# Keys of batches 2 and 3 turned inside batches 0 and 1, with their rope products on GpSimd

**Profiler page.** How to read it: one execution, slowest core, us unless ns; L and a number is a source line. 1 busy time by engine, 2 the same in 40 slices (tenths; PEclk the granted TensorE clock), 3 DMA queues, 4 the chain that set the end, 5 groups by cost and what they waited for, 6 DMA issues and landing times.

```text
span 265.7 us, 4286 instructions; the slowest of 8 cores (260.5 to 265.7 us)
## 1 busy us (share of the span) xinstructions
PE 244.7 (92%) x1683; PEld 139.4 (52%) x1683; DVE 166.7 (63%) x264; ACT 124.3 (47%) x246; POOL 101.5 (38%) x67
## 2 busy tenths in 40 slices
PE   6579999999998999989999999999998799879995
PEld 2467654544443444434444655655786397454553
DVE  0107688866659979686796476968754535464354
ACT  1014452475448735676345485554543364351431
POOL 9000202029992699817999620000006003201423
PEclk9999999999999999999999999999999999997999
DMA  6999699687000100007980000000000000000001
GB/s 166 215 308 285 209 311 263 136 286 248 0 4 0 33 0 0 2 0 232 314 302 2 0 0 4 0 2 1 0 2 0 0 2 0 0 2 0 0 1 39
DMA packets 8379, 22.40 MB, mean 84 GB/s; under 512 B 2384, under 2 KB 3928, under 8 KB 7720
## 3 DMA queue, kind: packets, MB, share of 16 engines
q1 hardware_dynamic: 8360, 22.14, 28.4%
HBM read 19.48 MB, written 0.26 MB: 74 GB/s over the span
## 4 chain that ended last, share of the span: by engine, by line
PE 73%; POOL 8%; ACT 5%; DMA 5%; DVE 4%; issue 3%; SPq 1%; POOLq 0%; ACTq 0%; DVEq 0%
PE v_bank L1494 9%; PE s_bank L1473 7%; POOL shared L693 7%; PE s_bank L1479 6%; DMA shared<-in_qk 5%; PE v_bank L1508 4%; PE m_bank L1443 4%; PE m_bank L1760 3%; PE m_bank L1446 2%; PE w_bank L1539 2%; PE m_bank L1365 1%; PE m_bank L1664 1%; PE m_bank L1351 1%; PE w_bank L1528 1%; PE w_bank L1388 1%
## 5 line engine op out<-in xcount | busy, mean ns | idle before, releaser
L1030 DVE TENSOR_REDUCE maxes<-m_bank 128x1 f32<-128x801 f32 (+1 forms) x64 | 61.8, 987 | 25.2 <-PE m_bank L1443 21.7
L693 POOL TENSOR_TENSOR shared<-shared 128x1024 f32<-128x1024 f32 x24 | 57.1, 2379 | 33.2 <-ACT shared L825 30.3
L825 ACT ACTIVATE shared<-s_bank 128x512 f32<-128x512 f32 (+1 forms) x78 | 45.2, 597 | 40.0 <-PE s_bank L1479 39.8
L1473 PE MATMUL s_bank<-q_both,keys 128*64 128x512 f16 (+1 forms) x200 | 40.3, 384 | 3.2 <-ACT shared L825 2.7
L1494 PE MATMUL v_bank<-shared,kv_area 128*64 128x512 f32 (+1 forms) x156 | 40.1, 593 | 0.0
L1479 PE MATMUL s_bank<-q_shift,keys 65*64 65x512 f16 (+1 forms) x200 | 39.9, 381 | 0.0
L706 POOL TENSOR_TENSOR x_res<-x_res,turned_area 128x256 f32<-128x256 f32 x4 | 3.8, 951 | 82.0 <-DVE queries_area L204 82.0
L1473 PEld LDWEIGHTS s_bank<-q_both,keys 128*64 128x64 f16 (+1 forms) x200 | 11.6, 109 | 27.2 <-issue 11.8
L1443 PE MATMUL m_bank<-keys,q_both 128*64 128x512 f16 x192 | 24.4, 334 | 0.0
L1082 DVE TENSOR_TENSOR shared<-shared 128x512 f32<-128x512 f32 (+1 forms) x24 | 16.5, 689 | 6.6 <-ACT shared L827 5.6
L1479 PEld LDWEIGHTS s_bank<-q_shift,keys 65*64 65x64 f16 (+1 forms) x200 | 11.7, 109 | 13.8 <-issue 11.4
(11 more groups left out here) (307 smaller groups left out, 389.4 us busy)
## 6 DMA issues: line engine op xcount, KB each, us to landing
wo<-in_wo SPq DMA_DIRECT2D x2, 2048.0 KB, 10.1
shared<-in_qk SPq DMA_DIRECT2D x4, 576.0 KB, 9.9
shared<-in_wq SPq DMA_DIRECT2D x4, 512.0 KB, 14.8
rope<-in_w SPq DMA_DIRECT2D x2, 1024.0 KB, 10.4
rope<-in_experts SPq DMA_DIRECT2D x1, 2048.0 KB, 17.0
rope<-in_ctx SPq DMA_DIRECT2D x4, 384.0 KB
q_both<-q_hi SPq DMA_DIRECT2D x8, 128.0 KB, 6.7
keys<-keys SPq DMA_DIRECT2D x4, 200.1 KB, 2.7
```

The costliest lines, as they stand in the source:

```text
L693: pool.tensor_tensor(sums[b % 2][:, :, :], before[:, :, :], probs[k % RING][:, :, :], ALU.add).then_inc(sum_added[b % 2], 1)
L825: act.activation(probs[k % RING][0:rows(t), half, :], s_bank[u % 2][0:rows(t), :], ACT.Exp).then_inc(exp_done, 1)
L1030: dve.tensor_reduce(maxes[:, g, part:part + 1], m_bank[k][:, 0:end - first], AX.X, ALU.max).then_inc(max_taken, 1)
L1473: pe.matmul(part, k_both[b][:, keys_at], unit_queries(q_both, b, u), start=True, stop=False)
```

**Timings so far.**

- median of 3 runs: 265.06 us (264.31 to 265.68)
- the profiled execution: 267.51 us
- span of the slowest core in it: 265.7 us
- spans of the 8 cores: 260.5 to 265.7 us
- TensorE matmuls busy: 244.7 us (92%)
- VectorE busy: 166.7 us (63%)
- ScalarE busy: 124.3 us (47%)
- GpSimd busy: 101.5 us (38%)

**Task.**

```
kv_rope = kv_c * cos + rotate_half(kv_c) * sin        # kv_c: 1601 x 64 per batch
q_r     = einsum(bshq, hqr -> bhsr)(q_big, W_qr)      # 16 heads, 64 rows
k_r     = einsum(bld, hdr -> bhlr)(kv_rope, W_kr)
scores  = einsum(bhsr, bhlr -> bhsl)(q_r, k_r)
attn    = softmax(scores, axis=-1)                    # over the 1601 keys
ctx_c   = einsum(bhsl, bld -> bhsd)(attn, kv_rope)
```

**Change tried.** The rope products of batches 2 and 3 go from VectorE to GpSimd, which makes them and the rope sums ahead of its adds of batch 0; the low halves of batch 2 also stand ahead of these adds, and those of batch 3 behind them. ScalarE makes the high halves after units 6 and 8 of batch 0. The transposes and the copies are split in two parts, of 8 and 5 key tiles, and both parts go through one bank (the one that also holds the sums of the exponentials) after units 18 and 21 of batches 0 and 1. The counts that others wait for follow.

```diff
@@ -49,7 +49,8 @@
 SUMS_U = 9
 OUT_U = 23
 SHIFT_U = 24
-KEY_HIGH_U = 21
+KEY_HIGH_U = (6, 8)
+TURN_U = (18, 21)
 
 LAST_BATCH_U, LAST_HOLD_U = 1, (2, 15)
 LAST_LAG = 2
@@ -129,6 +130,11 @@
     if b < B - 1:
         return q[:, FILLS * half:FILLS * half + FILLS, b, :, :].rearrange("p g a s -> p g (a s)")
     return q.rearrange("p (e g) b a s -> p e g b (a s)", e=2)[:, :, FILLS // 2 * half:FILLS // 2 * half + FILLS // 2, b, :]
+
+
+def turned_parts(n, part=1):
+
+    return n + 1 if n < 2 else 2 * n - 1 + part
 
 
 def held_cols(n):
@@ -515,7 +521,7 @@
         JOBS = 12
         JOB_BANK = (M0, M0 + 1, M1, M1 + 1, M0, M0 + 1, S1, V, S1, V, S1, V)
         FILL_BANK = (W, S0, W, S0)
-        KEY_BANKS = ((V, S1), (S0, W), (M0, M0 + 1), (M0, M0 + 1))
+        KEY_BANKS = ((V, S1), (S0, W), (W, W), (W, W))
         TILE_BANKS = (bank[0:4], bank[4:8])
         EXPERT_BANK = (2, 3, 1)
         LAST_BANK = ((2, 3), (1, 3))
@@ -565,6 +571,14 @@
 
             return [(bank[KEY_BANKS[n][0]].bitcast(F16), range(0, KEY_SPLIT)), (bank[KEY_BANKS[n][1]].bitcast(F16), range(KEY_SPLIT, KT))]
 
+        def rope_products(engine, n):
+
+            engine.wait_ge(raw_in[n], 16 * 2)
+            if n > 0:
+                engine.wait_ge(rope_done, n)
+            engine.tensor_tensor(products.rearrange("p t k (d r) -> p t k d r", r=2), raw[n].unsqueeze(2).broadcast_to([P, KT, 2, DC]).rearrange("p t k (d r) -> p t k d r", r=2),
+                                 turns.unsqueeze(4).broadcast_to([P, KT, 2, DC // 2, 2]), ALU.mult).then_inc(products_made, 1)
+
         def rope_sum(engine, n):
 
             halves = "p t (e d) -> p t e d"
@@ -602,7 +616,7 @@
             def place_keys(n):
 
 
-                sp.wait_ge(keys_copied, n + 1)
+                sp.wait_ge(keys_copied, turned_parts(n))
                 sp.dma_start(k_one[n][0:DC, 0:L], k_both[n][DC:P, 0:L]).then_inc(keys_placed, 16)
 
             for n in range(4):
@@ -656,7 +670,7 @@
                     sp.wait_ge(score_ready, UNITS)
                     sp.dma_start(pair_v, a["pair_v"]).then_inc(pair_v_in, 16)
 
-                    sp.wait_ge(keys_turned, B)
+                    sp.wait_ge(keys_turned, turned_parts(B - 1))
                     for name, dst in LATE.items():
                         if name != "x_wo":
                             sp.dma_start(dst, a[name]).then_inc(late_in, 16)
@@ -691,9 +705,8 @@
                         pool.wait_ge(sum_added[b % 2], ADDS * (b // 2) + k - 1)
                     before = probs[0] if k == 1 else sums[b % 2]
                     pool.tensor_tensor(sums[b % 2][:, :, :], before[:, :, :], probs[k % RING][:, :, :], ALU.add).then_inc(sum_added[b % 2], 1)
-                if b < 2:
-                    rope_sum(pool, b + 2)
-                    key_lows(pool, b + 2)
+                if b == 0:
+                    key_lows(pool, 3)
 
             def add_row(stage, t):
 
@@ -739,6 +752,10 @@
             pool.wait_ge(rest_made, 2)
             rope_sum(pool, 1)
             key_lows(pool, 1)
+            for n in range(2, B):
+                rope_products(pool, n)
+                rope_sum(pool, n)
+            key_lows(pool, 2)
             for b in range(B - 1):
                 add_probs(b)
             sum_heads()
@@ -774,13 +791,15 @@
                 act.wait_ge(to_query_turned, n + 1)
                 act.activation(to_query_of(n), bank[JOB_BANK[TO_QUERY + n]].rearrange("p (c m) -> p c m", c=2), ACT.Copy).then_inc(to_query_copied, 1)
 
-            def copy_keys(n):
-
-                act.wait_ge(keys_turned, n + 1)
-                for src, tiles in key_tiles(n):
+            def copy_keys(n, parts=(0, 1)):
+
+                for part in parts:
+                    act.wait_ge(keys_turned, turned_parts(n, part))
+                    src, tiles = key_tiles(n)[part]
                     width = min(L, P * tiles[-1] + P) - P * tiles[0]
                     last = act.activation(k_both[n][:, P * tiles[0]:P * tiles[0] + width], src[:, 0:width], ACT.Copy)
-                last.then_inc(keys_copied, 1)
+                    if part == 1 or n >= 2:
+                        last.then_inc(keys_copied, 1)
 
             def query_copy(n):
 
@@ -827,8 +846,10 @@
                         act.activation(last_probs(u)[0:rows(t)], s_bank[u % 2][0:rows(t), :].rearrange("p (e c) -> p e c", e=2), ACT.Exp).then_inc(exp_done, 1)
                     if 0 < b < B - 1 and u == HOLD_U:
                         hold(b - 1)
-                    if b < 2 and u == KEY_HIGH_U:
-                        key_highs(b + 2)
+                    if b == 0 and u in KEY_HIGH_U:
+                        key_highs(2 + KEY_HIGH_U.index(u))
+                    if b + 2 < B and u in TURN_U:
+                        copy_keys(b + 2, (TURN_U.index(u),))
                     if b + 1 < B and u == SHIFT_U:
                         shift_copy(b + 1)
                     if b == B - 2 and u == UNITS - 1:
@@ -992,22 +1013,12 @@
             join(0)
             for b in range(B):
                 exps(b)
-                if b + 2 < B:
-                    copy_keys(b + 2)
             for piece, *of in LATER:
                 if piece in PIECES:
                     PIECES[piece](*of)
 
         @block.vector
         def _(dve):
-            def rope_products(n):
-
-                dve.wait_ge(raw_in[n], 16 * 2)
-                if n > 0:
-                    dve.wait_ge(rope_done, n)
-                dve.tensor_tensor(products.rearrange("p t k (d r) -> p t k d r", r=2), raw[n].unsqueeze(2).broadcast_to([P, KT, 2, DC]).rearrange("p t k (d r) -> p t k d r", r=2),
-                                  turns.unsqueeze(4).broadcast_to([P, KT, 2, DC // 2, 2]), ALU.mult).then_inc(products_made, 1)
-
             def copy_to_query(n):
 
                 dve.wait_ge(to_query_turned, n + 1)
@@ -1285,10 +1296,10 @@
             layernorm_rows(dve, steps, x_tiles, [y_first[:, t, :] for t in range(GT)], mv[:, :, :], root[:, :]).then_inc(rows_ready, 1)
 
             dve.wait_ge(turns_in, 16)
-            rope_products(0)
+            rope_products(dve, 0)
             rope_sum(dve, 0)
             key_lows(dve, 0)
-            rope_products(1)
+            rope_products(dve, 1)
             copy_to_query(0)
             copy_to_query(1)
             query_lows(0)
@@ -1297,7 +1308,6 @@
                     query_lows(1 + LOWS_MAX.index(i))
                 take_max(0, i)
             shift(0)
-            rope_products(2)
             join(0)
             for b in range(B - 1):
                 for i in range(MAXES):
@@ -1310,8 +1320,6 @@
                 if b == 2:
                     add_out(0)
                     norm_stats("att0", 0)
-                if b == 0:
-                    rope_products(3)
                 for k in range(POOL_ADDS + 1, ADDS):
                     add_probs(b, k)
                 if b == 2:
@@ -1401,11 +1409,17 @@
                         last = pe.matmul(bank[JOB_BANK[TO_OUT + n]][both_rows(e), D * i:D * i + D], wkv[:, h, :], wo[:, h, :], start=True, stop=True)
                 last.then_inc(job_ready, 1)
 
-            def turn_keys(n):
-
+            def turn_keys(n, parts=(0, 1)):
 
                 pe.wait_ge(key_low, n + 1)
-                for dst, tiles in key_tiles(n):
+                if n >= 2:
+
+                    pe.wait_ge(joined_copied, 1)
+                    if n > 2:
+                        pe.wait_ge(norm_done, n - 2)
+                    if parts == (1,):
+                        pe.wait_ge(keys_copied, turned_parts(n, 0))
+                for dst, tiles in [key_tiles(n)[part] for part in parts]:
                     for t in tiles:
                         at = P * (t - tiles[0])
                         last = pe.transpose(dst[:, at:at + P], k_split[n][:, t, :, :].rearrange("p a d -> p (a d)"), ident16[:, :])
@@ -1417,7 +1431,7 @@
                 first, end = KEY_HALVES[part]
                 if i == 0:
 
-                    pe.wait_ge(keys_copied, n + 1)
+                    pe.wait_ge(keys_copied, turned_parts(n))
                     pe.wait_ge(to_query_copied, 2)
                     if n > 0:
 
@@ -1836,6 +1850,8 @@
                             values(b, t)
                         if u == SUMS_U and b > 0:
                             add_keys(b - 1)
+                    if b + 2 < B and u in TURN_U:
+                        turn_keys(b + 2, (TURN_U.index(u),))
                     if b == 2 and u == OUT_U:
                         project_out(0, 1)
                     if not final and u == SHIFT_U:
@@ -1844,10 +1860,6 @@
                         for piece, *of in EARLY.get(u, ()):
                             if piece in PIECES:
                                 PIECES[piece](*of)
-                if b + 2 < B:
-
-                    pe.wait_ge(max_taken, MAXES * (b + 2))
-                    turn_keys(b + 2)
             for v in range(UNITS - LAST_LAG, UNITS):
                 last_values(v)
             add_keys(B)
```

**Effect.** Change in run time: +1.4%.

| | before | after |
|---|---|---|
| median of 4 runs each | 265.37 us (264.31 to 266.19) | 268.97 us (268.19 to 269.43) |
| ratio | | 1.0135, 95% interval 1.0087 to 1.0183 |
| the profiled execution | 267.51 us | 268.53 us |
| spans of the 8 cores in it | 260.5 to 265.7 us | 263.6 to 266.7 us |
| batch 0 | 28.2 us | 29.4 us |

The change made the kernel slower. The last three lines are the best ruler: each is the time from one making of the shift of the scores (VectorE's neg_max reduction) to the next. Batches 0 and 2, and batch 1 before, agree on all eight cores within 0.1 us, while the starts of batch 0 differ by up to 3.5 us from core to core. Batch 0 is 1.2 us longer, batch 2 is 1.85 us shorter, and batch 1 is 3.5 to 5.1 us longer.

A forecast was written before the change was run, and what follows sets the result against it. TensorE, with hardly an idle moment inside batches 0 and 1, was taken as the bound, so only its stalls could be won: about 1.1 us at each of two batch changes, 2.2 us, giving 263.0 us, range 261.6 to 265.3.

The forecast's parts named there:

- The step that failed: Batch change: GpSimd's sums end about 83, VectorE's four take 5.20 us to 88.2, about 1.2 us sooner than before.
- Each batch change: At batches 0 to 1 and 1 to 2: about 1.1 us won of TensorE's 1.15 us wait for a score bank.
- GpSimd's rope products: In batch 0 on GpSimd: about 4 us each, from 1.95 us for half the elements, done before unit 8.
- the transposes cost no more in mid-batch than at its end: Among the scores of units 18 and 21: the 13 transposes keep their 0.90 us, so nothing is counted for them.
- The size of the gain: Over the two batch changes: about 1.1 us at each, 2.2 us in all.
- The strongest way to the other side: Late products stall ScalarE in units 6 to 8, sums end 3 us later, maxima hold TensorE: about 266.5 us; slower 0.12.

**Why the prediction was wrong.**

**Main cause.** The prediction was 263.0 us, faster; the kernel became slower, 268.97 us against 265.37, because one term was missing from it: what GpSimd and VectorE cost each other when they run side by side. The change lets GpSimd's eight sums of batch 0 end at 82.4 us instead of 77.8. VectorE's own four sums continue them, and now wait for the eighth; so they begin together with whatever GpSimd does next. VectorE's sums then run beside GpSimd twice: the first beside the low halves of batch 3, which the change leaves directly behind GpSimd's sums (2.72 us instead of 1.24), the last beside GpSimd's first sum of batch 1 (3.19 us). The four take 8.66 us instead of 5.20, TensorE stands for 2.90 us at the third piece of the next maxima, and then runs 3.3 us at a granted clock of 0.53. Batch 1 (the time from one making of the shift of the scores to the next) went from 32.4 to 36.2 us on the slowest core. With nothing but the low halves of batch 3 moved to the middle of batch 1, the four sums took 5.2 us, though the first still waited for GpSimd's eighth, the stall was gone, batch 1 took 31.5 us, and the kernel was 0.6% faster than before (ratio 0.9943, 0.9904 to 0.9982) where the change is 1.35% slower.

**The step that failed.** The prediction let VectorE's four sums begin at about 83 us, when GpSimd's are done, and take the 5.20 us that they took before, so that VectorE would be free at 88.2, early enough for the next maxima. The start was right to half a microsecond (82.45), but the sums took 8.66 us, and VectorE was free at 91.1. The 5.20 us came from a batch change at which GpSimd stood idle beside VectorE's sums (84.17 to 89.37) until 88.72, when the last of them was under way. The trace before had the warning. These are rows of its timeline (start, us, engine, line, operation):

```profile
52.71 1.89 DVE L1008 TENSOR_TENSOR rope<-rope 128x1664 f32<-128x1664 f32 x1
...
80.73 1.76 POOL L580 TENSOR_TENSOR rope<-kv_area,rope 128x832 f16<-128x832 f32 x1 [1.01 <-ACT rope L770]
...
88.72 20.41 POOL L693 TENSOR_TENSOR shared<-shared 128x1024 f32<-128x1024 f32 x8 [6.23 <-ACT shared L825]
```

VectorE's rope products took 1.89 us at 52.71, with GpSimd idle; the same operation for the next batch, begun at 80.90 beside GpSimd's low halves, took 3.34 us. The prediction read only the second, and only as the time until which VectorE was held.

**How the loss divides.** Batch 1 took 36.2 us on the slowest core and 31.5 us without the collision, 4.7 us between them (up to 6.0 us on other cores, where the low clock lasted longer). The stall is 2.9 of it. With the stall filled by 13 matmuls whose result nobody uses, batch 1 took 34.5 us at a full clock, so the low clock is the other 36.2 - 34.5 = 1.7. Of the stall, about 1 us is the first meeting (TensorE waited 0.94 us when GpSimd's sums of batch 1 were held until VectorE was done) and 2 us the second. The second came only through the first: with the low halves moved away VectorE's last sum had begun before GpSimd's sums of batch 1 did.

**What was right.** Each batch change gained about what was forecast: at both, TensorE's wait of 1.15 us for the copies of the new keys became 0.25 (0.9 us won, 1.1 forecast), and batch 2 went from 32.2 to 30.4 us, a part of which is the transposes that left it for batch 1. GpSimd's rope products were in time: 3.35 us each against an estimate of 4, the second sum of products over at 54.2 us, before unit 6. That the transposes cost no more in mid-batch than at its end was nearly right: from the first matmul to the next of another kind the 13 took 0.83 us at the batch end and 0.93 us in two parts, but batch 0, into which they came, grew by 1.2 us.

**The size of the gain.** From batches 0 to 2 at a full clock, without the collision: 29.4 + 31.5 + 30.4 = 91.3 us against 28.2 + 32.4 + 32.2 = 92.8, so 1.5 us won where the prediction counted 2.2. The two waits gave 1.8 us; the transposes took back about 0.3 (an estimate from these sums). The measured 0.6% of the run with the low halves moved away (0.0057 x 268.9 = 1.5 us) agrees, though its interval, 0.2 to 1.0%, is wide. Without the collision the kernel would thus have taken about 263.9 us, an estimate (265.37 - 1.5), near the 263.0 forecast.

**The named risk.** The strongest way to the other side that the prediction named was late rope products, ScalarE held in units 6 to 8, and maxima that hold TensorE: 266.5 us. The last link is what happened; its cause was another, so it was named by luck. The products were not late, and ScalarE waited in those units for nothing but TensorE's scores, 0.3 us at most: only the collision made VectorE's sums end late. The low clock behind the stall had no place in that forecast either.

**What to carry to other kernels.**

When work moves from VectorE to GpSimd, ask not only when each will be done but what the two will do at the same moment. A duration taken from the trace may hold only for the neighbour it had there; the same operation at two places of one trace (1.89 and 3.34 us here) shows the price of the neighbour. Where one engine's work waits for the end of another's, the two meet by construction, and what stands next in the other's queue runs beside it. And a stall on TensorE should be priced with the clock that follows it: here 2.9 us of standing still cost 4.6.

**What the runs showed of the hardware that was not expected.**

Two-input sums on VectorE (128 x 1024, 32 bit) took 1.24 us alone, and 2.70 to 3.19 us when GpSimd had begun an instruction of its own shortly before; VectorE's maxima from PSUM took 0.99 us with GpSimd busy and with GpSimd idle alike. The first comer lost nothing: the low halves that VectorE met took 1.77 us, as elsewhere. GpSimd waits in its turn: in the change its second sum of batch 1, begun at 90.17 while VectorE's last sum ran until 91.11, took 3.15 us where 2.36 is usual. The Trainium skill, page SBUF — State Buffer, section "Who interferes with whom", says that the order of issue decides who blocks, and of a reduction on trn2 that it never contends; both agree with these numbers.

A stall of TensorE of 0.94 us, in the run in which GpSimd's sums of batch 1 were held until VectorE was done, left the granted clock at 1.00 (87.5 to 92 us of that run); the one of 2.9 us in the change was followed by a stretch at 0.53. The Trainium skill, page TensorE: Matmul & The Clock Gate, section "What's actually happening", names the two levels, 1.2 GHz for an idle array and 2.4 GHz for a busy one; the stretches at 0.53 and 1.00 agree.

In the series in which the kernel before took 268.89 us the granted clock also stood at a level between the two. From the run with the low halves of batch 3 moved to the middle of batch 1 (core 0, batch 2; length, busy time of TensorE's matmuls, weight loads, VectorE, ScalarE, GpSimd, then the granted clock, DMA share and GB/s):

```profile
120.00:124.00 4.00, 4.00 (x34) 1.70 (x32) 3.15 (x4) 2.66 (x5) 3.39 (x3) 1.00 1.09 324
124.00:130.00 6.00, 6.00 (x46) 2.67 (x44) 4.28 (x5) 2.39 (x4) 5.71 (x3) 0.96 0.92 321
130.00:136.00 6.00, 6.00 (x38) 2.47 (x36) 5.00 (x6) 2.39 (x4) 4.85 (x3) 0.81 0.24 82
```

TensorE is busy without a gap there, and the clock falls to 0.81; batch 2 took 33.0 us on this core. In the other series, in which the kernel before took 265.04 us, no core showed this level in batches 0 to 2 of the change: batch 2 took 30.4 us on all of them.

The Trainium skill, page TensorE: Matmul & The Clock Gate, section "Seeing it yourself", tells of a peak-current limiter that takes a whole die to 13/16 of the clock, 0.8125, when several of its cores run dense matmuls, and holds it while the load lasts. The level agrees with the 0.81 of the trace, the rest does not: in batch 0 of the same run cores 2 and 3 stood at 0.81 for about 15 us while cores 0 and 1 of the same die stayed at 1.00, and on cores 4 to 7 it ended in the middle of batch 2. Whether it was this limiter, no run here shows.
